# Router and attention output stage of an eight-core decoder, with branches joined on TensorE and sums of weights moved to other stages

## What was changed

The ternary matrices are loaded during the recurrence, into buffers that its own tiles held before. Their rounding becomes a scale with an added constant on VectorE and a Sign on ScalarE; GpSimd only clears a buffer. VectorE still weighs the four branches, but TensorE adds them by matmuls against the identity, which also turns them; the two sums of squares come from small matmuls, in two halves, and both norm weights go into the matrices instead of into the rows. The products for the context leave `route`: the folded values and the bank values of the first cross attention go into that attention's beginning (evicted by VectorE instead of ScalarE), the key tokens and all of the Gram matrix into the feed-forward part, where of the Gram matrix one 128x128 quarter is no longer computed but turned from another. The reciprocal square root is fitted with one operation less. The spline stage puts loops over tiles together and takes the sigmoid of the chosen cluster's tiles only.

```diff
-    do(eng.tensor_tensor(tmp, out, out, ALU.mult))
+    do(eng.scalar_tensor_tensor(tmp, out, RS_K, out, ALU.mult, ALU.mult))
     do(eng.tensor_tensor(tmp, tmp, v, ALU.mult))
     do(eng.scalar_tensor_tensor(w, tmp, RS_C, tmp, ALU.add, ALU.mult), lag=1)
-    do(eng.scalar_tensor_tensor(v, tmp, RS_A, tmp, ALU.add, ALU.mult), lag=1)
-    do(eng.tensor_scalar(w, w, RS_D, None, ALU.add))
-    do(eng.scalar_tensor_tensor(tmp, v, RS_B, w, ALU.add, ALU.mult))
-    do(eng.scalar_tensor_tensor(out, tmp, RS_K, out, ALU.mult, ALU.mult))
+    do(eng.scalar_tensor_tensor(v, tmp, RS_A, tmp, ALU.add, ALU.mult))
+    do(eng.scalar_tensor_tensor(tmp, v, RS_B, out, ALU.add, ALU.mult))
+    do(eng.scalar_tensor_tensor(out, w, RS_D, tmp, ALU.add, ALU.mult))
...
+                        sp.wait_ge(br_r, 1)
+                        sp.wait_ge(vt_c, NT)
+                        for dst, src in tern_loads:
+                            load(sp, dst, src, tern_in)
...
-                        for dst, src in tern_loads:
-                            load(sp, dst, src, tern_in)
...
-                        pe.wait_ge(ws_p, 1)
-                        pe.matmul(PS[:, 6, P:P + 2], ones[:, :], wsum[:, :], start=True, stop=True).then_inc(ws_r, 1)
...
+                            if m_ == 1:
+                                pe.wait_ge(c_tc, 1)
+                                pe.wait_ge(ws_p, 1)
+                                pe.matmul(PS[:, 5, 480:482], ones[:, :], wsum[:, :], start=True, stop=True).then_inc(ws_r, 1)
...
+                        def join(b):
+                            if b == 3:
+                                pe.wait_ge(b_c, 3)
+                            pe.wait_ge(wgh, b + 1)
+                            for c in range(ND):
+                                for i in range(NOUT):
+                                    m = pe.matmul(PS[:, b, c * P:(c + 1) * P], wO[b][:, i * D + c * P:i * D + (c + 1) * P], ident[:, :], start=i == 0, stop=i == NOUT - 1)
+                            m.then_inc(mx, 1)
+                        def sums(half):
+                            pe.wait_ge(b_c, 3)
+                            for b in tiles_of(half):
+                                pe.wait_ge(sq_r, b + 1)
+                                for c in range(ND):
+                                    at = D + (b * ND + c) * 4
+                                    m = pe.matmul(PS[:, 4, at:at + 4], mixsq[:, b % 2, c, :], msw[:, c, :], start=True, stop=True)
+                            m.then_inc(ms_p, 1)
+                        def scales(half):
+                            pe.wait_ge(ms_r, half + 1)
+                            pe.wait_ge(lr, 2)
+                            for b in tiles_of(half):
+                                if b >= 2:
+                                    pe.wait_ge(mxs_r, b - 1)
+                                for c in range(ND):
+                                    m = pe.transpose(PS[:, 6 + b % 2, c * P:(c + 1) * P], msb[:, b, c * P:(c + 1) * P], ident[:, :])
+                                m.then_inc(sc_p, 1)
+                        def attn_out(half):
+                            for b in tiles_of(half):
+                                pe.wait_ge(mxs_r, b + 1)
+                                for c in range(ND):
+                                    m = pe.matmul(PS[:, b, D:2 * D], mixT[:, c, b * P:(b + 1) * P], wo0[:, c, :], start=c == 0, stop=c == ND - 1)
+                                m.then_inc(wop, 1)
+                        join(0)
+                        join(1)
+                        join(2)
+                        pe.wait_ge(wo_r, ND)
+                        sums(0)
+                        join(3)
+                        scales(0)
+                        sums(1)
+                        attn_out(0)
+                        scales(1)
+                        attn_out(1)
...
-                        gram_half(pe, 0, 4)
...
+                            if m_ == RC - 2:
+                                act.wait_ge(lift_r, 1)
+                                do(act.activation(f2[:, :, :].rearrange("p c n -> p (c n)"), w2f, ACT.Sign, bias=lift[:, 0:1]), lag=1)
...
+                            act.wait_ge(mx, b + 1)
+                            if b >= 2:
+                                act.wait_ge(ms_p, 1)
+                            do(act.activation(mixsq[:, b % 2, :, :], PS[:, b, 0:D].rearrange("p (c i) -> p c i", c=ND), ACT.Square), sq_r, lag=1)
+                            do(act.activation(mixT[:, :, b * P:(b + 1) * P], PS[:, b, 0:D].rearrange("p (c i) -> p c i", c=ND), ACT.Copy), mt_c, lag=1)
...
-                        for j, bank in enumerate(FOLD_BANKS):
-                            act.wait_ge(vw_p, j + 1)
-                            do(act.activation(xvw[:, 2 * j:2 * j + 2, :].rearrange("p k n -> p (k n)"), PS[:, bank, :], ACT.Copy), vw_c, lag=1)
...
+                        act.wait_ge(lift_r, 2)
+                        do(act.activation(f1[:, :, :].rearrange("p c n -> p (c n)"), w1f, ACT.Sign, bias=lift[:, 0:1]), lag=1)
...
-                        pool.wait_ge(rest_in, 16 * len(rest_loads))
-                        for b in range(NB):
-                            pool.wait_ge(mx, b + 1)
-                            do(pool.tensor_tensor(mw[:, b, :], mix[:, b, :], mixw[:, :], ALU.mult), mw_r)
-                        for b in range(NB):
-                            pool.wait_ge(m2, 2 * b + 2)
-                            do(pool.tensor_tensor(mix[:, b, :], mw[:, b, :], onormw[:, :], ALU.mult), mww_r)
-                        pool.wait_ge(wsc_r, 1)
-                        rounded(pool, do, w2f, 1)
-                        do(pool.tensor_scalar(f2[:, :, :].rearrange("p c n -> p (c n)"), w2f, 1.0, None, ALU.min))
+                        do(pool.memset(yv[:, :, :, :], 0.0))
...
-                        rounded(dve, do, w1f, 0)
+                        dve.wait_ge(norm_in, 16 * len(norm_loads))
+                        for c in range(ND):
+                            do(dve.tensor_copy(msw[:, c, 0:2], twohead[:, :]), lag=1)
+                            do(dve.tensor_scalar(msw[:, c, 2:4], twohead[:, :], mixw[:, c:c + 1], mixw[:, c:c + 1], ALU.mult, ALU.mult), lag=1)
+                            do(dve.tensor_scalar(wo0[:, c, :], wo0[:, c, :], mixw[:, c:c + 1], onormw[:, 0:1], ALU.mult, ALU.mult), wo_r, lag=1)
+                        for n, wf in enumerate((w2f, w1f)):
+                            do(dve.tensor_scalar(wf, wf, wsc[:, 1 - n:2 - n], ROUND, ALU.mult, ALU.add), lift_r, lag=1)
...
-                        def join(b):
-                            do(dve.tensor_reduce(mix[:, b, :], wO[b % 2].rearrange("p (i n) -> p n i", i=NOUT), X, ALU.add), mx, lag=1)
...
+                        def mix_scale(half):
+                            dve.wait_ge(ms_p, half + 1)
+                            v = sums_of(half)
+                            now = [msv[:, i, 2 * half:2 * half + 2, :, :] for i in range(5)]
+                            do(dve.tensor_scalar(now[0], v[:, :, :, 0, :], EPS / DH, EPS * EPS, ALU.mult, ALU.add))
+                            do(dve.scalar_tensor_tensor(now[1], v[:, :, :, 1, :], 1.0 / DH, now[0], ALU.mult, ALU.add))
+                            flat = [ms[:, i, 2 * half * H:2 * (half + 1) * H] for i in range(5)]
+                            rsqrt(dve, do, flat[0], flat[1], flat[3], flat[4])
+                            do(dve.tensor_copy(msb[:, 2 * half:2 * half + 2, :].rearrange("p b (h d) -> p (b h) d", h=H), bc(flat[0], DH)), ms_r)
+                        def scale_mix(half):
+                            for b in tiles_of(half):
+                                dve.wait_ge(mt_c, b + 1)
+                                dve.wait_ge(sc_p, b + 1)
+                                mixed = mixT[:, :, b * P:(b + 1) * P]
+                                do(dve.tensor_tensor(mixed, mixed, PS[:, 6 + b % 2, 0:D].rearrange("p (c i) -> p c i", c=ND), ALU.mult), mxs_r, lag=1)
+                        mix_scale(0)
+                        scale_mix(0)
+                        mix_scale(1)
+                        scale_mix(1)
...
+                pe.wait_ge(xv_c, ND)
+                pe.wait_ge(rest_in, 16 * len(rest_loads))
+                for j, bank in enumerate(FOLD_BANKS):
+                    if j == 4:
+                        pe.wait_ge(xvw_c, 1)
+                    fold(pe, (2 * j, 2 * j + 1), lambda pair: xv[:, pair % 2, pair // 2 * 2:pair // 2 * 2 + 2, :].rearrange("p j m -> p (j m)"),
+                         lambda pair: xwo[:, pair % 2, :], lambda k: PS[:, bank, k % 2 * D:(k % 2 + 1) * D]).then_inc(xvw_p, 1)
+                pe.wait_ge(xvw_c, 3)
+                for o in range(YC):
+                    for c in range(ND):
+                        m = pe.matmul(PS[:, 5 + o // 4, o % 4 * P:o % 4 * P + MEM], ywkv[:, c, YI + o * P:YI + (o + 1) * P], cT[:, c, :], start=c == 0, stop=c == ND - 1)
+                m.then_inc(yv_p, 1)
                 pe.wait_ge(pads, 1)
```

(106 more changed lines are left out.)

195 lines of the change are left out of this document (81 added, 114 removed).

## The computation

```python
# outs = [local_out, mid_out, delta_out, v_direct], each (B, L, H=4, dh=64)
router_feat = concatenate([hidden_states] + feats, -1)          # D=256 and 14*H
h1 = silu(router_feat @ r_w1 + r_b1)
logits = (h1 @ r_w2 + r_b2).reshape(B, L, H, 4)
p = softmax(logits, -1)
p = p * (1.0 - 4.0 * FLOOR) + FLOOR
mixed = sum(p[..., i:i+1] * outs[i] for i in range(4))
rms = sqrt(mean(mixed * mixed, -1) + EPS_MIX);  mixed = mixed / rms * mix_w
rms2 = sqrt(mean(mixed * mixed, -1) + EPS_NORM); o_n = mixed / rms2 * onorm_w
return o_n.reshape(B, L, H * dh) @ Wo
# weights of the feed-forward part (256 x 1024, twice)
scale = 1.0 / clip(mean(abs(w)), 1e-05)
q = clip(round(w * scale), -1.0, 1.0) / scale
```

## The kernel as it stood

| what | value |
|---|---|
| median of 3 runs | 559.41 us (558.54 to 560.59) |
| profiled execution, its own time | 562.48 us |
| its span, slowest core | 560.7 us (cores 553.8 to 560.7) |
| granted clock of the cores | 0.861 to 0.881 |
| PE busy | 433.7 us, 77% |
| DVE busy | 367.1 us, 65% |
| ACT busy | 252.9 us, 45% |
| POOL busy | 99.2 us, 18% |

### Its profile

The page is one execution under the profiler, slowest core; times in us unless marked ns, Lnnn a source line. Parts: engine busy times, 40 slices in busy tenths (PEclk is TensorE's granted clock), DMA queues, the critical chain, the costliest instruction groups (busy, mean ns, idle before and its releaser), DMA issues. The chain is left out here.

```text
span 560.7 us, 7585 instructions; the slowest of 8 cores (553.8 to 560.7 us)
## 1 busy us (share of the span) xinstructions
PE 433.7 (77%) x2336; PEld 338.9 (60%) x2336; DVE 367.1 (65%) x998; ACT 252.9 (45%) x731; POOL 99.2 (18%) x95
## 2 busy tenths in 40 slices
PE   3895557775977985999685986878999998897660
PEld 3444446665876883377544762647888887786420
DVE  0467578995687783399937689882851332568777
ACT  1377515566577741313138845512222237693200
POOL 3004230133155473008501000000000000000000
PEclk9987667999978996967796997998999968799585
DMA  7700000000000001754335000040000000000001
GB/s 209 212 2 15 0 1 1 2 1 1 2 1 1 2 1 34 225 108 132 66 98 208 1 1 1 10 141 1 0 2 0 1 0 2 0 2 0 0 1 37
DMA packets 23672, 21.31 MB, mean 38 GB/s; under 512 B 10843, under 2 KB 22120, under 8 KB 23120
## 3 DMA queue, kind: packets, MB, share of 16 engines
q1 hardware_dynamic: 23504, 20.82, 13.1%
q0 software_dynamic: 128, 0.02, 0.1%
HBM read 20.26 MB, written 0.56 MB: 37 GB/s over the span
## 5 line engine op out<-in xcount | busy, mean ns | idle before, releaser
L894 POOL TENSOR_TENSOR scratch<-scratch 128x512 f32<-128x512 f32 x26 | 34.6, 1356 | 71.4 <-ACT scratch L765 71.4
L1858 PE MATMUL PS<-bias,bk 128*128 128x256 f32 x128 | 34.1, 393 | 1.5 <-ACT bias L293 1.5
L608 PE MATMUL PS<-ident,U 128*128 128x128 f32 x96 | 18.8, 328 | 20.9 <-ACT U L791 20.4
L2216 POOL TENSOR_TENSOR resid<-xa,bet 128x512 f32<-128x512 f32 x2 | 2.5, 1266 | 181.8 <-DVE xa L248 181.8
L1865 PE MATMUL PS<-bv,xvw 128*128 128x256 f32 x128 | 33.7, 390 | 0.0
L1899 ACT ACTIVATE xvw<-PS 128x256 f32<-128x256 f32 x32 | 12.3, 384 | 42.8 <-PE PS L1858 42.7
L1445 ACT ACTIVATE sc<-PS,minus_max,rq 128x78 f32<-128x78 f32 x64 | 25.7, 433 | 6.1 <-DVE minus_max L1474 5.9
L608 PEld LDWEIGHTS PS<-ident,U 128*128 128x128 f32 x96 | 11.6, 157 | 27.1 <-ACT U L791 20.3
L1858 PEld LDWEIGHTS PS<-bias,bk 128*128 128x128 f32 x128 | 24.7, 196 | 5.4 <-ACT bias L293 2.0
L1865 PEld LDWEIGHTS PS<-bv,xvw 128*128 128x128 f32 x128 | 25.2, 197 | 3.7
L463 DVE SCALAR_TENSOR_TENSOR acckv<-rawkv,convw,acckv 128x512 f32<-128x512 f32 x24 | 16.3, 748 | 16.2 <-ACT acckv L431 16.1
(11 more groups left out here) (451 smaller groups left out, 1155.9 us busy)
## 6 DMA issues: line engine op xcount, KB each, us to landing
bk<-in_L_xattn_Wkv SPq DMA_DIRECT2D x1, 2048.0 KB
bv<-in_L_attn_k SPq DMA_DIRECT2D x1, 2048.0 KB, 17.0
bk<-in_L_attn_kT SPq DMA_DIRECT2D x1, 2048.0 KB, 12.2
bv<-in_L_attn_v SPq DMA_DIRECT2D x1, 2048.0 KB, 10.1
bias<-biasrow SPq DMA_DIRECT2D x16, 77.0 KB, 3.7
ywq<-in_L_ffn_w1T SPq DMA_DIRECT2D x1, 1024.0 KB, 7.0
ywo<-in_L_ffn_w2T SPq DMA_DIRECT2D x1, 1024.0 KB, 11.5
ywq<-in_L_xattn_Wq SPq DMA_DIRECT2D x1, 1024.0 KB, 6.4
```

Of the source, the lines that this page charges most:

```text
L608: m = pe.transpose(PS[:, t, pr * P:(pr + 1) * P], Tsec[t][:, pr * P:(pr + 1) * P], ident[:, :])
L894: do(pool.tensor_tensor(early[:, c, :], early[:, c, :], prod[:, c, :], ALU.add), taps_p, lag=1)
L1858: m = pe.matmul(PS[:, 4 + k % 2, 0:W], bk[:, c, n * P:(n + 1) * P], xsT[:, c, half * W:(half + 1) * W], start=c == 0, stop=c == ND - 1)
```

## Expected

The prediction took the route stage to be bound by a late-starting chain through VectorE. Its terms, -17 + 5.5 + 4 - 2 - 1.3 = -10.8 us, gave 548.6 us, with a range of 542 to 554.

## Timing with the edit

New time over old: 0.9728, so faster.

The kernel after took 544.15 us (median; before, on the same chip, 559.95 us), a ratio of 0.9728 with a 95% interval of 0.9710 to 0.9746: 15.8 us faster. In the profiled execution its eight cores took 539.3 to 542.4 us (before 553.8 to 560.7) at a granted clock of 0.889 to 0.895 (before 0.861 to 0.881).

A forecast was written before the change was run, and what follows sets the result against it.

The forecast's parts named there:

- the folds' and bank values' place: First cross attention: about 10 us of folds and bank values meet some 5 us of idle TensorE, adding 5.5 us.
- the feed-forward part: Feed-forward part: the second Gram row, half as long, and the key tokens add about 4 us together.
- the early load: Route: loading the ternary matrices earlier buys only about 1 us, as TensorE's router matmuls hide VectorE's 14.25 us wait.
- the shorter root: Over the whole kernel: the shorter reciprocal root saves about 2 us.
- The way to the other side: Route gains only 10 us, moved matmuls cost 14 us in the next two stages: about 562 us; slower had 0.03.
- this stretching: Route: VectorE's operations stretched beside GpSimd's rounding, an estimated 12 us that goes with the rounding.
- Route as a whole: Route stage: stepping through the new order puts its end 17 us earlier.
- the 3 us of order: Route, joins back on VectorE: its in-order work starts the mix scale about 3 us later, 547 us in all.
- The spline stage: Spline stage: the filler ends when VectorE's gates do, so only merged work behind it counts, minus 1.3 us.

## Afterwards

### Why the prediction was right in its sign and too small in its size

The prediction said 548.6 us, a gain of 10.8 us on 559.4; the kernel gained 15.8 us (559.95 to 544.15). The direction and the main mechanism held. Of the sum's terms the folds' and bank values' place was priced too low, the feed-forward part too high, the early load too low, the shorter root probably too high, and the granted clock of later stages was missing. These misses partly cancel, so that the sum came within 4.5 us of the measured time is in part luck. The way to the other side that the prediction feared, a route that gains only 10 us and moved matmuls that cost 14, did not come: route gained 19.2 us, and the stages that took over its work became 8.4 us longer.

**The main cause: GpSimd's rounding no longer runs beside VectorE's small operations.** Before, VectorE's ten operations of the mix scale (the factor from the two norms by which the mixed branches are multiplied) on 128x16 values took 14.5 us (258.5 to 273.0), single ones up to 4.49 us, while GpSimd rounded a ternary matrix for 14.5 us. With that matrix taken off GpSimd in the kernel before, the operations took 0.17 to 0.66 us each, route fell by 10.8 us on the median core, and the kernel took 551.7 us (ratio 0.9842, 0.9783 to 0.9901). With the rounding put back into the kernel after, one operation took 4.36 us again, route was 9.8 us longer and the cores took 12.3 us more. The prediction priced this stretching at 12 us of route, so it was right in cause and nearly in size.

The Trainium skill, SBUF — State Buffer, section "SBUF: two separate sides", says that VectorE, in operations with two SBUF inputs or in a mode that uses two ports, and GpSimd share a port pair under an exclusive lock, held for a whole instruction. The traces agree on the contention, but only in part on its form: the 4.49 us operation ended at 266.65, in the middle of the GpSimd operation from 262.10 to 269.21. With the rounding put back into the kernel after, the 4.36 us operation ended at 256.22, in the middle of the GpSimd operation from 251.69 to 258.79, and four more with two inputs then took 0.16 to 0.17 us each beside it.

**Route as a whole: predicted -17 us, measured -19.2.** Of the 19.2 us, 6.8 lie ahead of the mix scale, which began 33.9 us behind the stage's start instead of 40.7, and 12.4 between its start and the layer norm. Beside the stretch, the joins on TensorE carry a part: with the joins back on VectorE the mix scale began 3.0 us later and route was 5.5 us longer. The prediction saw the 3 us of order. It did not see that TensorE's clock falls where TensorE waits for VectorE's joins: the granted clock in route was 0.72 with VectorE's joins and 0.86 with TensorE's, and two output products took 3.76 us instead of 1.97.

**The early load: predicted about 1 us, and that step was too small for the new order.** It was argued that TensorE's router matmuls hide the wait. In the kernel before they nearly do: VectorE's sums began 11.8 to 14.9 us behind the stage's start, by core, and its first operation on the logits 21.6 to 23.1 us behind it, where the kernel after, which waits for no load, reaches it at 20.8 us. Route took 66.5 to 67.3 us on all these cores. With the late load put back into the kernel after (and the sum's matmul and one Sign behind it), the sums began 14.6 to 18.1 us and the first operation on the logits 23.9 to 27.7 us behind the start, and route took 50.4 to 57.2 us for 47.7, by when the load landed (ratio to before 0.9875, 0.9763 to 0.9987, for 0.9728). So the early load was worth 2.7 us or more there. A landing some 3 us later cost some 6 us because the sum's matmul stands ahead of the logits in TensorE's order: on the late cores TensorE waited about 4.6 us for it, and its 40 records of logits then took 8.7 us instead of 4.68 (5.6 to 6.5 on the early cores), at a granted clock of 0.80 in route instead of 0.86.

**The first cross attention: predicted +5.5 us, measured +9.0.** The prediction put about 10 us of folds and bank values into some 5 us of idle TensorE. The step that failed is the idle time taken as free. TensorE idled 1.07, 0.97 and 2.76 us there before, but the two short waits lie between the score products, ahead of the folds in its order, and still stand in the kernel after (1.07 and 0.97 us). Only the 2.76 us could be filled, and folds and bank values took 8.18 + 3.69 = 11.9 us, which leaves 9.1. The wait that could be filled, in TensorE's timeline before (core 6):

```profile
299.96 0.45 PE L1426 MATMUL PS<-ident,sc 128*128 128x128 f32 x1 [2.76 <-DVE sc L1481]
```

These are the two timelines of VectorE around the first weighted scores, before and then after:

```profile
298.78 0.20 DVE L1479 RECIPROCAL exp_sums<-exp_sums 128x8 f32<-128x8 f32 x1 [1.41 <-ACT spare L1448]
```

```profile
286.21 0.69 DVE L1598 COPY xvw<-PS 128x512 f32<-128x512 f32 x1 [0.50 <-PE PS L2378]
286.82 0.19 DVE L1485 RECIPROCAL exp_sums<-exp_sums 128x8 f32<-128x8 f32 x1
```

The scaling of the first scores stands in VectorE's order behind five evictions, and they behind TensorE's 8.18 us of folds. From VectorE's first score operation to that reciprocal it is 12.4 us after, and was 5.1 us before (293.67 to 298.78), though its input was ready (ScalarE ended at 279.5). The query product ahead took 5.43 us instead of 3.72. With the folds alone put back at the end of route, this stretch took as long as in the kernel after (48.0 us for 48.1) and route 2.8 us more: the folds then ended 6.3 us behind route's layer norm, which kept the next stage waiting, and the bank values took 7.11 us instead of 3.69. The cores took 4.6 us more in all.

**The feed-forward part: predicted +4 us, measured -0.3.** Here the idle time was underrated, and part of the difference is clock: on two cores of the kernel before, and on all cores once one matrix was off GpSimd, the first half took 33.3 to 33.4 us at a granted clock of 0.95 to 0.97, where the others took 34.0 to 34.1 at 0.90. Against 33.3 + 9.6 us the 33.5 + 9.9 us after are +0.5. TensorE's timeline, core 2 of the kernel before and then core 3 of the kernel after:

```profile
337.20 3.67 PE L2326 MATMUL PS<-ywo,yv 128*128 128x256 f32 x18
344.17 3.89 PE L2326 MATMUL PS<-ywo,yv 128*128 128x256 f32 x22 [3.30 <-ACT O L1712]
```

```profile
329.26 3.66 PE L1697 MATMUL PS<-bk,cT 128*77 128x512 f32 x8
333.98 4.00 PE L2378 MATMUL PS<-ywo,yv 128*128 128x256 f32 x22 [1.06 <-ACT O L1758]
...
351.42 3.79 PE L2366 MATMUL PS<-bv 128*128 128x128 f32 x32
```

The key tokens (3.66 us) fill a wait for ScalarE that is 1.06 us now, and the second Gram row (3.79 us) mostly fills another. Moved as one piece ahead of the first down product instead, a Gram half lengthened this part by 7.7 us (33.3 to 41.0). The smaller row and its place may make the difference; that was not tried.

**A term that was missing: the granted clock in stages whose code hardly changed, 3.7 us gained in two of them and up to 1.6 lost in the last.** Windows of core 0: bank attention and last cross attention in the kernel before, then in the kernel after (length first, the clock third from the end).

```profile
381.13:419.08 37.95, 36.46 (x170) 31.39 (x169) 19.48 (x68) 8.49 (x21) 0.00 (x0) 0.96 0.00 1
446.70:508.51 61.81, 53.88 (x301) 47.63 (x300) 34.11 (x108) 41.83 (x162) 0.00 (x0) 0.94 0.00 1
```

```profile
367.93:404.20 36.27, 34.78 (x169) 30.17 (x168) 19.12 (x65) 8.47 (x21) 0.00 (x0) 1.00 0.00 1
431.81:491.63 59.82, 52.28 (x301) 46.16 (x299) 33.50 (x103) 41.89 (x162) 0.00 (x0) 0.97 0.00 1
```

The kernel before with one matrix off GpSimd has the same code in both stages as the kernel before, and there core 0 took 36.26 us at 1.00 and 60.08 us at 0.97. So nearly all of the 1.7 and 2.0 us comes with the clock, and at most some 0.3 us with the shorter root. With the rounding, VectorE's joins or the folds put back into the kernel after, the bank attention kept its 36.3 us, the last cross attention took 61.8 to 62.9 us again, and the last stretch 37.7 to 38.5 us instead of 39.3. Why the clock stays up in the kernel after is open.

**The shorter root: predicted -2 us, not measured by itself.** One root on 128x4 values took 1.22 us instead of 1.36. Stretches with little else changed, at a granted clock that did not differ or hardly did, became shorter by 0.3 us (second half of the first cross attention), 0.3 (last cross attention), 0.1 (its second half) and nothing (bank attention), so the term was probably too large.

**The spline stage: predicted -1.3 us, measured -0.5 with the last layer norms.** The filler matmuls (turns that TensorE makes while VectorE works) still stand in the chain, and their length moved. These are TensorE's timelines on core 0 of the kernel after, and then of the kernel after with the rounding put back, whose code is the same here:

```profile
508.89 9.27 PE L1877 MATMUL PS<-fb,ident 128*128 128x512 f32 x14
```

```profile
522.17 8.07 PE L1879 MATMUL PS<-fb,ident 128*128 128x512 f32 x14
```

On the median core the last stretch took 39.3 us in the first and 37.7 in the second (before 39.8). So the new code here can save 2.1 us, more than was forecast, and the kernel after loses 1.6 of it, 1.2 of that in the filler.

### What to carry to other kernels

Look for tiny VectorE operations that take microseconds in a timeline, and ask what GpSimd runs beside them: here the cure for 11 us was one operation and one Sign elsewhere. Idle time of an engine takes moved work for free only where nobody waits in order behind it, and only where it lies behind the moved work's place in the order: key tokens and a Gram row of 7.5 us together cost about 0.5 us in the feed-forward part's waits, while folds and bank values of 11.9 us, ahead of VectorE's softmax, cost 9.0. Price matmuls by the granted clock of their new place, not of the old, and read a gain in stages with unchanged code as clock before crediting the change.

### What the runs showed of the hardware

- Beside GpSimd operations of 2.0 to 7.1 us on 128x2048 floats, some VectorE operations on 8 to 16 values in each partition took 0.9 to 4.5 us, and like ones between them 0.17 us. GpSimd's longest operation took 7.11 us in the kernel before and 7.10 us in the kernel after with the rounding back, both times beside VectorE's operations; no run shows it alone.
- The same 32 matmul records took 3.69 us in the kernel after and 7.11 us with the folds moved, about twice. The Trainium skill, TensorE: Matmul & The Clock Gate, "Part 1: The HAM clock gate", has two levels, 1.2 GHz and 2.4 GHz, set by how busy TensorE has been; this pair of durations agrees with two such levels.
- Identical code in the last cross attention took 60.1 to 63.4 us on the cores of one execution (the kernel before with one matrix off GpSimd), so single stages carry up to 3 us that no edit made.
